# Expert rows of a mixture-of-experts layer, weighted by their slot, added into token sums in DRAM by indirect DMAs

## The chip, the cores and the metric

One core of one Trainium2 chip runs the whole kernel. The metric is the device time of one execution in microseconds, from the median of several runs. Differences of a few tenths of a percent are within what repeated runs of one kernel show.

## What is computed

An adaLN attention layer is followed by a mixture of experts, in float32. Only the second part matters here, and is cut to its core:

```python
logits = x @ gate_w.T; scores = softmax(logits)          # 2048 tokens, 32 experts
topk_w, topk_ids = top_k(scores, 4)
topk_w = topk_w / sum(topk_w)
# C = 2 * N // E = 512 slots per expert; slot = place of the token in its expert's queue
buf[e, pos] = x[token]                                   # tokens past slot 511 are dropped
act = silu(buf @ w13_gate) * (buf @ w13_up); eo = act @ w2
routed[token] += eo[e, min(pos, C - 1)] * topk_w         # four experts per token
out = x + h + routed + shared_expert(x)
```

A token whose place is past the last slot reads the row of slot 511 of its expert (the index is clipped), so that row counts for several tokens.

## The kernel before, in words

The kernel has three stages. First it loads and splits weights. Then it goes through eight batches of 256 tokens (attention, and routing two batches behind). Last comes the expert part, in steps of 128 rows each. Every step is the same work: four transposes of the rows (step_rows, line 866), twelve matmuls (step_gate_up, line 859), two transposes of the hidden rows (step_hidden) and six matmuls (step_down, line 871). Weights and inputs are split into a high and a low part, so that three float32r matmuls make one float32 product. ScalarE makes the high parts (line 1101), VectorE the low parts (line 1461).

**Order of the steps.** Eight steps of the shared expert (tiles 0 to 7) come first, then the 32 experts with two to four steps each (85 in all with this input; the number of steps of each expert is read from `meta`, steps_of, line 330), then the other eight steps of the shared expert, called the rear (line 933 for TensorE, 1546 for VectorE). Every engine has its own instruction stream, written out by hand, and waits on semaphores. Each stream is in order.

**Routing.** For each batch, choose (line 1313) takes the top four experts, place (line 1343) computes each token's slot, and POOL scatters the token's number into a slot table in DRAM, eight indirect DMAs of 128 entries per batch (scatter, line 557). After the last scatter the table is loaded, turned (line 963) and written as integers into idx_all (line 1514).

**Expert rows.** POOL gathers the 128 rows of each step from xn_scratch in DRAM into one of four xrows tiles by indirect DMAs (gather, line 606; the DMA is line 622). For that it copies the expert's four lists of row numbers (line 610) and reads three registers. ScalarE copies each step's output from PSUM into one of four orow buffers (out_rows, line 1116; named FIRST, MID1, MID2, LAST), and SP stores it into expert_rows in DRAM (store, line 418), one row per slot. SP also loads the weights of expert e+3 (load_expert, line 370), three buffers deep.

**Combining.** When all expert rows are stored, POOL gathers for each of the 16 token tiles its four slots' rows, 64 indirect DMAs (gather_slots, line 647; the DMA is line 653), into four buffers laid over the weight buffers. VectorE multiplies each by the token's weight and adds it to x_all (combine, line 1536, the operation is line 1542), one tile per rear step and the last eight after the rear. add_shared (line 1491) adds the shared expert's output of a step. SP stores each finished tile (line 475).

```python
def combine(tile, a, loads):
    dve.wait_ge(rows_c_in[a], 16 * TOPK * loads)
    for k in range(TOPK):
        add = dve.scalar_tensor_tensor(out=x_all[:, tile, :], in0=rows_c[:, a, k, :], scalar=w_all[:, tile, k:k + 1], ...)
```

**Around it.** Slots that no step computes must be defined, so 32 stores of 512 KB zero the upper half of each expert's slots early on (line 395); VectorE waits for them at the end of the first batch (line 1453). The first four tiles of the shared expert are loaded from POOL in the last batch, the next four after the scatters (shared_rows, line 551). store_xn (line 397) stores each normalised tile and waits for its landing.

## Time and profile before

| | us |
|---|---|
| median of 3 runs | 1131.91 |
| lowest and highest | 1129.4, 1135.94 |
| the profiled execution | 1134.37 |
| its span | 1132.5 |

The profile is of one execution. The span goes from its first to its last instruction; 1.9 us lie around it. PE is TensorE (PEld its weight loads), DVE VectorE, ACT ScalarE, POOL GpSimd and SP SyncE; a q behind a name is the engine's sequencer. A row of a group gives busy time in us, the mean in ns, the idle time before the operations, and what ended it. The granted clock is 1.0 for TensorE's upper level, 0.5 for the lower. DMA figures are the mean busy share of the 16 DMA engines and GB/s. The expert steps run from about 560 to 1021 us, the rear from there to about 1070.

### The profile page before, as it was taken

The numbers are of one execution on the slowest core, as the hardware profiler recorded it, in microseconds if no ns is written. First come the engines' busy times: TensorE is split into PE (matmuls) and PEld (weight loads), VectorE is DVE, ScalarE is ACT, GpSimd is POOL, SyncE is SP. The second block draws the span as 40 slices with busy tenths as digits, with TensorE's granted clock in tenths as the row PEclk, the third lists the DMA queues.
The fourth block names the chain that finished last, engine by engine and source line by source line (L and its number), as shares of the span: only waits on it lengthen the run. The fifth ranks groups of instructions, "written<-read, shape, count | busy, mean of one in ns | idle before, by whom it ended". The sixth has DMA issues, their size and how long they took to land.

```text
span 1132.5 us, 21494 instructions
## 1 busy us (share of the span) xinstructions
PE 931.8 (82%) x5221; PEld 715.4 (63%) x5222; DVE 688.4 (61%) x1478; ACT 586.1 (52%) x1477; POOL 385.3 (34%) x433
## 2 busy tenths in 40 slices
PE   5768999799998986786799899899998899897600
PEld 5546667566676764574676668677776677685500
DVE  2467788788788876643455655555455645555654
ACT  2357676658676765332255655555556546561100
POOL 3415233545546351261211121122211211206674
PEclk9969999999999998688899999999999999998955
DMA  7349200000000003134345675665656755636665
GB/s 254 129 173 399 83 1 19 11 10 20 1 20 1 20 2 75 65 68 95 112 137 203 212 257 181 220 216 189 202 185 205 250 175 180 227 112 221 199 206 172
DMA packets 74952, 155.90 MB, mean 138 GB/s; under 512 B 8792, under 2 KB 10840, under 8 KB 74896
## 3 DMA queue, kind: packets, MB, share of 16 engines
q1 hardware_dynamic: 59792, 113.54, 28.9%
q0 software_dynamic: 15104, 41.67, 13.4%
q8 instruction: 28, 0.46, 0.2%
q14 instruction: 28, 0.23, 0.1%
HBM read 107.63 MB, written 47.55 MB: 137 GB/s over the span
## 4 chain that ended last, share of the span: by engine, by line
PE 54%; DVE 11%; issue 10%; POOL 8%; ACT 6%; DMA 6%; SPq 3%; POOLq 1%; another core or an unknown queue 0%; DVEq 0%; ACTq 0%
PE psS L863 23%; PE psS L878 9%; PE psS L668 6%; POOL wbuf L653 5%; ACT probs L1057 3%; POOL rs L503 3%; PE psS L691 3%; SPq L395 2%; DMA xn_scratch<-xn 2%; PE psP L813 2%; PE psF L729 2%; PE psO L842 2%; PE psF L730 2%; PE psF L731 2%; DVE nmax L1370 2%
## 5 line engine op out<-in xcount | busy, mean ns | idle before, releaser
L863 PE MATMUL psS<-wsplit,xT_hi 128*128 (+1 forms) x808 | 263.9, 408 | 22.6 <-DVE wsplit L1461 22.3
L863 PEld LDWEIGHTS psS<-wsplit,xT_hi 128*128 128x128 f32 x808 | 147.3, 190 | 62.5 <-issue 33.7
L863 PE MATMUL psS<-wsplit,xT_lo 128*128 (+1 forms) x404 | 159.3, 394 | 0.0
L622 POOL DMA_INDIRECT xrows<-xn_scratch,idx_cur x85 | 83.9, 987 | 214.1 <-PE psS L668 117.9
L1461 DVE TENSOR_TENSOR wsplit<-wbuf,wsplit (+1 forms) x204 | 131.9, 687 | 34.0 <-ACT wsplit L1101 33.5
L878 PE MATMUL psS<-wsplit,hidT_hi 128*128 (+1 forms) x404 | 138.1, 423 | 14.7 <-DVE hidT_lo L1501 14.7
L1057 ACT ACTIVATE probs<-psS,nmax 128x256 f32<-128x256 f32 x256 | 117.8, 480 | 28.7 <-DVE nmax L1370 28.7
L1124 ACT ACTIVATE sg<-psS 128x256 f32<-128x256 f32 x101 | 38.7, 383 | 158.4 <-PE psS L863 158.4
L1101 ACT ACTIVATE wsplit<-wbuf (+1 forms) x204 | 117.6, 631 | 0.0
L1482 DVE TENSOR_TENSOR hid<-psS,sg 128x256 f32<-128x256 f32 x101 | 42.8, 423 | 109.1 <-ACT sg L1124 106.8
L1466 DVE TENSOR_TENSOR xT_lo<-psS,xT_hi 128x512 fp32r<-128x512 f32 x101 | 69.8, 691 | 50.0 <-ACT xT_hi L1106 49.9
L503 POOL TENSOR_TENSOR rs<-eps_kq,minus_half 128x16 f32<-128x16 f32 x32 | 94.4, 2949 | 2.7
L1370 DVE TENSOR_REDUCE nmax<-psS 128x4 f32<-128x1024 f32 x64 | 77.8, 1217 | 24.5 <-PE psS L691 21.2
L813 PE MATMUL psP<-ident,probs 128*128 128x128 f32 x512 | 72.8, 288 | 17.6 <-DVE xm L1249 7.7
L878 PEld LDWEIGHTS psS<-wsplit,hidT_hi 128*128 128x128 f32 x404 | 70.7, 194 | 25.4 <-issue 11.8
L863 PEld LDWEIGHTS psS<-wsplit,xT_lo 128*128 128x128 f32 x404 | 76.6, 190 | 16.0
L1120 ACT ACTIVATE orow<-psS 128x512 f32<-128x512 f32 x85 | 50.8, 598 | 65.4 <-PE psS L878 65.4
L813 PEld LDWEIGHTS psP<-ident,probs 128*128 128x128 f32 x512 | 60.3, 147 | 38.3 <-issue 30.4
L1501 DVE TENSOR_TENSOR hidT_lo<-psS,hidT_hi 128x256 fp32r<-128x256 f32 x101 | 42.5, 421 | 65.1 <-ACT hidT_hi L1138 65.1
L878 PE MATMUL psS<-wsplit,hidT_lo 128*128 (+1 forms) x202 | 81.6, 404 | 0.0
L562 POOL DMA_INDIRECT slot_table<-tok_id,scat_to x64 | 65.1, 1017 | 47.6 <-DVE scat_to L1363 29.5
L729 PE MATMUL psF<-wqkv_hi,xmT_hi 128*128 128x512 f32 x180 | 79.0, 439 | 2.8 <-DVE xmT_lo L1262 2.2
(178 smaller groups left out, 1741.0 us busy)
## 6 DMA issues: line engine op xcount, KB each, us to landing
wbuf<-in_L_ffn_w SPq DMA_DIRECT2D x32, 1024.0 KB
expert_rows<-orow SPq DMA_DIRECT2D x85, 256.0 KB, 2.5
expert_rows<-xn SPq DMA_DIRECT2D x32, 512.0 KB, 9.3
wbuf<-in_L_ffn_w SPq DMA_DIRECT2D x32, 512.0 KB
x_all<-in_x SPq DMA_DIRECT2D x8, 512.0 KB, 3.4
xn_scratch<-xn SPq DMA_DIRECT2D x16, 256.0 KB, 2.0
out_rows<-x_all SPq DMA_DIRECT2D x16, 256.0 KB, 3.1
wbuf<-in_L_cond_W_emb SPq DMA_DIRECT2D x1, 2048.0 KB, 11.5
```

Source lines behind the costliest of these rows:

```text
L503: pool.tensor_tensor(out, plus_eps[:, :], minus_half[:, 0:plus_eps.shape[1]], ALU.pow).then_inc(done, 1)
L622: pool.indirect_dma_start(out=xrows[:, c, :], out_offset=None, in_=xn_d, in_offset=bass.IndirectOffsetOnAxis(ap=idx_cur[:, c:c + 1], axis= ...
L668: last = pe.transpose(dst[:, i, 0:rows], src[:, i * width:(i + 1) * width], ident[0:rows, 0:rows])
L729: pe.matmul(dst[:, :], lhsT_hi[:, k, :], rhs_hi[:, k, :], start=(k == 0), stop=False)
L813: tr = pe.transpose(psP[:, a, c * TPB + t, :], probs[:, u % 2, a * TPB + t, c * P:(c + 1) * P], ident[:, :])
L863: mm = pe.matmul(psG1, xT, w[:, cols], start=start, stop=stop)
L878: mm = pe.matmul(psG2, hT, w[:, cols], start=start, stop=stop)
L1057: ex = act.activation(probs[:, u % 2, i, :], psS[:, u % 2, i // TPB, i % TPB, :], ACT.Exp, bias=nmax[:, u % 2, i:i + 1], accum_out=sums[:, ...
L1101: act.activation(hi, raw, ACT.Copy).then_inc(w_hi, 1)
L1370: dve.tensor_reduce(nmax[:, u % 2, :].rearrange("p (a t) -> p a t", a=HPU), psS[:, u % 2, :, :, :], AX_X, ALU.max, negate=True).then_inc(m ...
L1461: dve.tensor_tensor(lo, raw, hi, ALU.subtract).then_inc(w_split, 1)
L1466: dve.tensor_tensor(xT_lo[:, :, :], psXT, xT_hi[:, :, :], ALU.subtract).then_inc(xTs_ready, 1)
```

## The change

The slot table gets two columns, the token's number and its weight. The table starts with numbers from 2048 up (one for each slot of an expert), so that an unused slot points to a spare row. ScalarE scales each output row by the weight of its slot when it copies it to orow, and POOL adds the 128 rows into sum_rows in DRAM by one indirect DMA that accumulates. Rows of different experts may hit the same token, so the additions of one expert wait until the previous expert's have landed. The four gathers of an expert's rows are issued between the additions, two steps ahead, from lists that are kept in two sets.

A token past slot 511 needs that slot's row, unscaled. ScalarE copies the last rows of each expert (last_rows), SP stores row 127 into last_rows in DRAM. VectorE builds for each token and expert the weight of such a token (over_weights, in the shared steps), and in four rear steps TensorE multiplies these weights by the 32 last rows (over_rows).

In the rear, SP loads the sums with eight DMAs of 512 KB over the weight buffers, POOL adds them to x_all tile by tile, and VectorE adds the products of over_rows (add_over). The zero-fill covers 2560 rows (10 stores) in place of the upper half of 16384. The token weights are computed per batch (weigh, with its exp on ScalarE), and scatter waits for them and moves from unit 5 to unit 6 of a batch; the tiles of the first eight shared steps are loaded by SP. The first gathers no longer read registers.

The diff, cut, with indentation taken off:

```diff
-CHOOSE, SCATTER = {3: -2}, {5: -2}
-CHOOSE_LAST, SCATTER_LAST = {3: -2, 6: -1}, {6: -2}
+CHOOSE, CHOOSE_LAST = {3: -2}, {3: -2, 6: -1}
+EXPS, EXPS_LAST = {4: -2}, {4: -2, 7: -1}
+WEIGH = {5: -2}
+SCATTER = {6: -2}
+OV_ORDER = (0, 1, 3, 2)
+OV_STEP = 3
...
-    tab_d = nc.dram_tensor("slot_table", [E * CAP, 1], I32).ap()
-    eo_d = nc.dram_tensor("expert_rows", [E * CAP, D], F32).ap()
+    tab_d = nc.dram_tensor("slot_table", [E * CAP, 2], F32).ap()
+    sum_d = nc.dram_tensor("sum_rows", [NTOK + CAP, D], F32).ap()
...
-    sp.wait_ge(zeros_set, 2)
-    eo_cap = eo_d.rearrange("(e c p) d -> e p c d", c=CH, p=P)
-    with sp.Fori(0, E) as e:
-        sp.dma_start(eo_cap[e, :, 2:CH, :], xn[:, :, :]).then_inc(eo_zeroed, 16)
+    sp.wait_ge(zeros_set, 1)
+    sums_pairs = sum_d.rearrange("(n t p) d -> n p t d", t=2, p=P)
+    for n in range((NTOK + CAP) // (2 * P)):
+        sp.dma_start(sums_pairs[n], xn[:, :, :]).then_inc(sums_zeroed, 16)
...
-    sp.wait_ge(eo_zeroed, 16 * E)
+    sp.wait_ge(sums_zeroed, SUMS_ZEROED)
+    sp.wait_ge(v_ready, NT)
+    for c in range(CH):
+        sp.dma_start(xrows[:, c, :], xn_t[c]).then_inc(rows_shared[c], 16)
...
+    for j in range(1, SF):
+        for c in range(CH):
+            sp.wait_ge(xt_done, (j - 1) * CH + c + 1)
+            sp.dma_start(xrows[:, c, :], xn_t[j * CH + c]).then_inc(rows_shared[c], 16)
...
-    def store(step, row_tile, buf):
-        sp.wait_ge(orow_ready, step + 1)
-        sp.dma_start(eo_t[row_tile], orow[:, buf, :]).then_inc(orow_stored[buf], 16)
...
+    def store_last_row(e):
+        sp.wait_ge(last_ready, e + 1)
+        sp.dma_start(last_d[e:e + 1, :] if isinstance(e, int) else last_d[bass.ds(e, 1), :],
+                     last_row[P - 1:P, :]).then_inc(last_stored, 16)
+    def fetch(e):
+        sp.wait_ge(w_split, PIECES * (e + 2))
+        sp.wait_ge(w_loaded, 32 * (e + 3))
+        load_expert(e + WBUF)
+    fetch(0)
+    with sp.Fori(1, E - WBUF) as e:
+        fetch(e)
+        store_last_row(e - 1)
...
+    store_last_row(E - 1)
+    sp.wait_ge(last_stored, 16 * E)
+    sp.wait_ge(w_split, PIECES * (E + 2))
+    for j in range(CH):
+        sp.dma_start(last_in[j * E:(j + 1) * E, :], last_d[:, :]).then_inc(last_loaded, 16)
...
+    for buf, count in zip((FIRST, LAST, MID1, MID2), [E, E] + mids):
         sp.wait_ge(orow_stored[buf], 16 * count)
...
-        sp.wait_ge(acc_done, tile + 1)
+        sp.sem_inc(sums_complete, 1)
+    sum_pairs = sum_d.rearrange("(n t p) d -> n p t d", t=2, p=P)
+    for g in OV_ORDER:
+        for n in (2 * g, 2 * g + 1):
+            sp.dma_start(sums_in[:, 2 * n:2 * n + 2, :], sum_pairs[n]).then_inc(sums_loaded[n], 16)
+        if g < 2:
+            for i in range(2 * g, 2 * g + 2):
+                load_rows(CH + i, before_rear + (2 + i))
...
+    for i, g in enumerate(OV_ORDER):
+        for j in range(CH):
+            tile = CH * g + j
+            if tile < NT - CH + 1:
+                sp.wait_ge(over_added, CH * i + j + 1)
+                if tile >= SF * CH:
+                    sp.wait_ge(orow_ready, first_rear + (tile - SF * CH + 1))
+                store_out(tile)
+    for tile in range(NT - CH + 1, NT):
+        sp.wait_ge(over_added, NT)
+        sp.wait_ge(orow_ready, first_rear + (tile - SF * CH + 1))
+        store_out(tile)
...
     def scatter(b):
         pool_wait(scat_ready, b + 1)
+        pool_wait(w_ready, b + 1)
         for tile in range(TPB * b, TPB * b + TPB):
             for k in range(TOPK):
                 pool.indirect_dma_start(
                     out=tab_d, out_offset=bass.IndirectOffsetOnAxis(ap=scat_to[:, tile, k:k + 1], axis=0),
-                    in_=tok_id[:, tile:tile + 1], in_offset=None,
+                    in_=entry[:, tile, k, :], in_offset=None,
                     bounds_check=E * CAP - 1, oob_is_err=False).then_inc(scattered, 16)
...
+        pool.indirect_dma_start(
+            out=xrows[:, c, :], out_offset=None, in_=xn_d,
+            in_offset=bass.IndirectOffsetOnAxis(ap=rows, axis=0)).then_inc(rows_in[c], 16)
...
+    def add_rows(buf, rows):
+        pool.indirect_dma_start(
+            out=sum_d, out_offset=bass.IndirectOffsetOnAxis(ap=rows, axis=0),
+            in_=orow[:, buf, :], in_offset=None, compute_op=ALU.add).then_inc(orow_stored[buf], 16)
...
+    def copy_rows(e, half):
+        if isinstance(e, int) and e == E:
+            return
+        pool.tensor_copy(to_cur[:, half, :], rows_to[:, bass.ds(e * CH, CH)]).then_inc(idx_copied, 1)
+        width = CH if not isinstance(e, int) or e < E - 2 else 2 * (E - 1 - e)
+        if width:
+            pool.tensor_copy(from_cur[:, half, 0:width], rows_from[:, bass.ds((e + 1) * CH + 2, width)]).then_inc(idx_copied, 1)
+    def expert(e, half):
+        fixed = isinstance(e, int)
+        two_more, one_more = not fixed or e < E - 2, not fixed or e < E - 1
+        before = pool.value_load(meta[0:1, e, 0:1], min_val=SF * CH - 1, max_val=(SF + E) * CH)
+        more_steps = more_steps_of(e)
+        next_more = more_steps_of(e + 1) if one_more else None
+        following = before + more_steps
+        pool_wait(idx_copied, 2 * e + 2 if one_more else 2 * e + 1)
+        if not fixed or e:
+            pool_wait(orow_stored[LAST], 16 * e)
+        def common(tiles):
+            for c, buf in zip(range(tiles), (FIRST, MID1, MID2)):
+                pool_wait(orow_ready, before + (c + 2))
+                add_rows(buf, to_cur[:, half, c:c + 1])
+            if one_more:
+                pool_wait(xt_done, following + 3)
+                if two_more:
+                    gather(0, from_cur[:, half, 2:3])
+                extra_gathers(next_more, from_cur[:, half, 0:2])
+                pool_wait(rows_in[1], 16 * (e + 2))
+                copy_rows(e + 1, 1 - half)
+            pool_wait(orow_ready, following + 2)
+            add_rows(LAST, to_cur[:, half, tiles:tiles + 1])
+            if two_more:
+                pool_wait(xt_done, following + 4)
+                gather(1, from_cur[:, half, 3:4])
+            pool_wait(orow_stored[FIRST], 16 * (e + 1))
+            for c, buf in zip(range(1, tiles), (MID1, MID2)):
+                pool_wait(orow_stored[buf], 16 * (extra_before(pool, e, c + 1) + 1))
+        with pool.If(more_steps > 1):
+            with pool.If(more_steps > 2):
+                common(3)
+            with pool.Else():
+                common(2)
+        with pool.Else():
+            common(1)
...
+    for c in range(2):
+        pool_wait(xt_done, (SF - 1) * CH + c + 1)
+        gather(c, rows_from[:, c:c + 1])
+    copy_rows(0, 0)
+    pool_wait(xt_done, SF * CH)
+    extra_gathers(more_steps_of(0), rows_from[:, 2:CH])
+    for c in range(2):
+        pool_wait(xt_done, SF * CH + c + 1)
+        gather(c, rows_from[:, CH + c:CH + c + 1])
+    expert(0, 0)
...
+    for g in OV_ORDER:
+        for tile in range(CH * g, CH * g + CH):
+            pool_wait(sums_loaded[tile // 2], 16)
+            if SF * CH <= tile < NT - CH:
+                pool_wait(orow_ready, before + (tile - SF * CH + 2))
+            pool.tensor_tensor(x_all[:, tile, :], sums_in[:, tile, :], x_all[:, tile, :], ALU.add).then_inc(sums_added, 1)
...
+        rest(k, before + more_steps, (0, SF + 1, rows_shared) if last else (0, e + 2), w, split)
         first_product(k + 1, e + 1)
+    def over_rows(n):
+        g = OV_ORDER[n]
+        if n == 0:
+            pe.wait_ge(overT_sb, 1)
+            pe.wait_ge(last_loaded, 16 * CH)
+        else:
+            pe.wait_ge(over_added, CH * n)
+        for j, bank in enumerate(OV_BANKS):
+            rows = slice(j * E, (j + 1) * E)
+            mm = pe.matmul(bank, over_wT[rows, g, :], last_in[rows, :], start=True, stop=True)
+        mm.then_inc(over_ps, 1)
...
+            if i >= OV_STEP and i - OV_STEP < CH:
+                over_rows(i - OV_STEP)
...
+    def out_rows(k, buf, stored, column):
         act.wait_ge(g2_done, k + 1)
         wait(act, orow_stored[buf], 16 * stored)
-        act.activation(orow[:, buf, :], psG2, ACT.Copy).then_inc(orow_ready, 1)
+        act.activation(orow[:, buf, :], psG2, ACT.Copy, scale=slot_w[:, bass.ds(column, 1)]).then_inc(orow_ready, 1)
+    def last_rows(k, e):
+        act.wait_ge(g2_done, k + 1)
+        wait(act, last_stored, 16 * e)
+        act.activation(last_row[P - E:P, :], psG2[P - E:P, :], ACT.Copy).then_inc(last_ready, 1)
...
+            if buf == LAST:
+                last_rows(k_before, stored)
+            out_rows(k_before, buf, stored, column)
...
+    def weigh(b):
...
+        wait(dve, wexp_done, b + 1)
+        dve.reduce_sum(wsum[:, :], wexp[:, :, :], AX_X).then_inc(w_step, 1)
+        wait(dve, w_step, 2 * b + 1)
+        dve.reciprocal(wrec[:, :], wsum[:, :]).then_inc(w_step, 1)
+        wait(dve, w_step, 2 * b + 2)
+        dve.tensor_tensor(entry[:, tiles, :, 1], wexp[:, :, :], wrec[:, :].unsqueeze(2).to_broadcast([P, TPB, TOPK]),
+                          ALU.mult).then_inc(w_ready, 1)
+        wait(dve, w_ready, b + 1)
+        dve.scalar_tensor_tensor(out=ovw[:, tiles, :], in0=over[:, :, :], scalar=1.0 / SKIP, in1=entry[:, tiles, :, 1],
+                                 op0=ALU.mult, op1=ALU.mult).then_inc(ovw_ready, 1)
...
+        over_weights(k)
...
+            dve.tensor_copy(rows_to, psP[:, 0, 0, :]).then_inc(idx_ready, 1)
+            dve.tensor_scalar(rows_from, psP[:, 0, 0, :], float(NTOK - 1), None, ALU.min).then_inc(idx_ready, 1)
+            dve.tensor_copy(slot_w, psP[:, 0, 1, :]).then_inc(idx_ready, 1)
...
+        if OV_ORDER[n] == CH - 1:
+            dve.wait_ge(orow_ready, first_rear + CH + 1)
+        for j, bank in enumerate(OV_BANKS):
+            tile = CH * OV_ORDER[n] + j
+            dve.wait_ge(sums_added, CH * n + j + 1)
+            dve.tensor_tensor(x_all[:, tile, :], bank, x_all[:, tile, :], ALU.add).then_inc(over_added, 1)
...
             back(k + i, add=(before + i, SF * CH + i - 1) if i else None)
             if i + 1 < SR:
                 front(k + i + 1, i + 2 < SR)
-            combine(i, i % GBUF, i // GBUF + 1)
+            if i >= OV_STEP and i - OV_STEP < CH:
+                add_over(i - OV_STEP, k)
+        dve.wait_ge(over_added, NT)
         add_shared(before + SR, NT - 1)
```

## Rows read from the trace of the kernel before

**Rows 1.** The trace in windows: us, busy (count) of each engine, clock, DMA

```profile
600.00:1000.00 400.00, 372.52 (x1766) 291.60 (x1765) 220.13 (x395) 225.95 (x467) 80.77 (x102) 1.00 0.62 207
1028.00:1036.00 8.00, 0.70 (x6) 0.37 (x4) 3.65 (x6) 0.98 (x2) 6.53 (x8) 0.81 0.81 268
1036.00:1070.00 34.00, 27.88 (x124) 21.90 (x124) 27.75 (x46) 6.62 (x15) 23.78 (x27) 0.94 0.69 204
1070.00:1133.00 63.00, 2.93 (x6) 1.82 (x6) 29.23 (x40) 0.00 (x0) 38.24 (x43) 0.50 0.64 190
```

**Rows 2.** The chain of waits from 1010 to 1133 us, shares by line

```profile
by line: POOL wbuf L653 43.8%; issue 29.6%; PE psS L863 4.6%; POOL slot_cur L650 3.8%; DMA wbuf<-expert_rows,slot_cur 3.4%; PE psS L878 2.8%; DVE x_all L1542 2.5%; POOLq L150 2.0%; DMA expert_rows<-orow 1.7%; PE psS L668 1.1%; ACT orow L112
```

**Rows 3.** Groups by line from 1024 us on: busy, mean ns, idle

```profile
L653 POOL DMA_INDIRECT wbuf<-expert_rows,slot_cur x64 | 67.2, 1051 | 27.4 <-issue 17.2 <-POOL slot_cur L650 10.2
L1542 DVE SCALAR_TENSOR_TENSOR x_all<-wbuf,w_all,x_all 128x512 f32<-128x512 f32 (+1 forms) x64 | 48.4, 756 | 41.5 <-DMA wbuf<-expert_rows,slot_cur 36.6 <-DVE x_all L1542 1.1
...
L1495 DVE TENSOR_TENSOR x_all<-psS,x_all 128x512 f32<-128x512 f32 x8 | 5.5, 684 | 0.0
```

**Rows 4.** Timeline at the loop's end: start, duration, operation, [idle before]

```profile
1010.60 0.73 PE L863 MATMUL psS<-wsplit,xT_hi 128*128 128x512 f32 x2
...
1020.34 0.73 PE L863 MATMUL psS<-wsplit,xT_hi 128*128 128x512 f32 x2
...
1021.60 0.42 DVE L1501 TENSOR_TENSOR hidT_lo<-psS,hidT_hi 128x256 fp32r<-128x256 f32 x1 [1.31 <-ACT hidT_hi L1138]
...
1130.08 0.34 SPq L475 DMA_DIRECT2D out_rows<-x_all  x1
```

**Rows 5.** Chain at 131 us; timeline and a group of POOL

```profile
131.76 1.08 PE psS L691 x16
...
118.49 1.04 POOL L573 COPY wbuf<-wbuf 128x1024 f32<-128x1024 f32 x1 [7.95 <-PE psO L842]
...
L503 POOL TENSOR_TENSOR rs<-eps_kq,minus_half 128x16 f32<-128x16 f32 x25 | 73.8, 2954 | 2.1
```

**Rows 6.** DMA: line 622's landings; queues and the stores, 600 to 1000 us

```profile
DMA to landing us min/median/max: 3.1/3.6/7.7
...
q1 hardware_dynamic: 33584, 63.45, 44.9%
q0 software_dynamic: 5953, 19.47, 17.3%
...
expert_rows<-orow SPq DMA_DIRECT2D x73, 256.0 KB, 2.5
```

**Rows 7.** Timeline of POOL at one expert, and at the first gathers

```profile
791.83 0.19 POOL L610 COPY idx_cur<-idx_all 128x4 int32 x1 [3.64 <-DMA xrows<-xn_scratch,idx_cur]
795.51 0.97 POOL L622 DMA_INDIRECT xrows<-xn_scratch,idx_cur  x1 [3.50 <-issue]
796.79 0.95 POOL L622 DMA_INDIRECT xrows<-xn_scratch,idx_cur  x1 [0.30 <-issue]
...
549.38 1.03 POOL L622 DMA_INDIRECT xrows<-xn_scratch,idx_cur  x1 [1.89 <-issue]
```

**Rows 8.** Waits, 600 to 1000 us; timeline of ScalarE at one expert

```profile
PE psS L863 <- DVE wsplit L1461: 22.3, 18, 1.2
...
788.56 0.38 ACT L1124 ACTIVATE sg<-psS 128x256 f32<-128x256 f32 x1 [0.43 <-PE psS L863]
```

**Rows 9.** Chain of waits ahead of the loop; timeline of TensorE there

```profile
486.13 16.55 DMA xn_scratch<-xn
...
511.23 12.46 DMA xrows<-xn_scratch
...
552.76 1.12 PE L668 MATMUL psS<-ident,xrows 128*128 128x128 f32 x4 [4.87 <-DMA xrows<-xn_scratch,idx_cur]
```

**Rows 10.** Timeline of VectorE at 120 us; a group, 100 to 480

```profile
120.57 0.49 DVE L1211 TENSOR_SCALAR xs<-x_all,rsx 128x512 f32<-128x512 f32 x1 [3.55 <-DMA expert_rows<-xn]
...
L1338 DVE TENSOR_REDUCE mask<-onehot 128x64 f32<-128x256 f32 x7 | 4.3, 611 | 0.2
```

More of the change, by code:

```diff
@@ new lines, in _ @@
+            for c in range(2):
[8 more added lines that the diff above has]
+            expert(0, 0)
+            with pool.Fori(0, (E - 4) // 2) as pair:
+                expert(pair * 2 + 1, 1)
+                expert(pair * 2 + 2, 0)
@@ L1066, in probs_read @@
                     wait(act, pT_ps, UNITS * b + u + 1)
+                    if stage == FIRST_B and u == 1:
+                        act.wait_ge(table_cleared, 16)
                     if u % 2:
@@ L1090, in body @@
                         input_square(b + 2, XSQ[u][1])
+                    for at, off in (EXPS_LAST if stage == LAST_B else EXPS).items():
+                        if u == at and exists(off, stage):
+                            weights_exp(b + off)
                     if stage == LAST_B and u < PIECES:
@@ L1445, in body @@
                             small_read(kind, b + off, t, bank)
+                    for at, off in WEIGH.items():
+                        if u == at and exists(off, stage):
+                            weigh(b + off)
                     sums_of(u - 1)
@@ L1606, in _ @@
                 expert(e, False)
-            dve.wait_ge(w_ready, 1)
             dve.wait_ge(orow_ready, SF * CH)
             rear()
-            with dve.Fori(SR // GBUF, NT // GBUF) as i:
-                for a in range(GBUF):
-                    combine(GBUF * i + a, a, i + 1)
 _INS = ["x", "cond_2048", "L0_cond_W_emb", "L0_cond_b_emb", "L0_cond_g_norm", "L0_cond_W_qkv", "L0_cond_g_q", "L0_cond_g_k",
```

292 lines of the change are left out of this document (131 added, 161 removed).

## The prediction, made before the changed kernel was run

> **What bounds the kernel now.** I read the page first, where TensorE is the busiest engine by far; that is a mean over stages. So I went on to the windows by stage, the chain, and the timeline at the two ends of the expert loop. In the expert loop (600 to 1000 us) it is busy 372.5 of 400 us at full clock. From 1028 us on it is not: 0.7 of 8 us, 27.9 of 34, and 2.9 of the last 63 [rows 1]. The chain of waits from 1010 us on lies 43.8% on the slot gathers of line 653 and 29.6% on issue [rows 2]: 64 indirect DMAs, each 1.05 us of POOL, sit behind one another, and VectorE's 64 additions of 0.76 us wait 36.6 us for them [rows 3]. So the end of this kernel is POOL's: 64 gathers from 1024 us on, after which come one landing, four additions and a store. The change puts this work into the expert loop, where POOL is busy 80.8 of 400 us [rows 1].
>
> **The sum** is made against the profiled execution: span 1132.5 us, 1134.4 us in all, 2.5 above the median of 1131.91.
>
> **The tail.** The first rear step's hidT_lo is at 1021.6; the span ends 110.9 us after it [rows 4]. Without the gathers the eight rear steps follow TensorE's period. Two steps take 9.74 us (1010.60 to 1020.34), so 4.87 each [rows 4]. Four of the steps get four more matmuls (32 rows by 512 columns on four row groups). Sixteen of 256 columns took 1.08 us [rows 5], so four of 512 are 0.54. VectorE's share in such a step is four additions of 0.68 [rows 3] beside 2.2 us of old work, 4.9 us, where it now does 3.1 us of combining beside the same work; that does not lengthen the period. Seven periods are 3 x 4.87 + 4 x 5.41 = 36.3 us. Transposes 0.4, step_down 1.4 (the usual six matmuls), the last addition 0.7 and the last store, 2.4 us from issue to the end of the span [rows 4], make 41.2. I add 2.8 for the lower granted clock that TensorE shows when it has stood (0.81 from 1028 to 1036 us [rows 1]) and for sums that come a little late: 44.0. The tail gives 66.9 us.
>
> Do the sums come in time? The last addition in DRAM can be issued about 1021.5; with its landing (below) the sums are complete at 1028. Eight loads of 512 KB follow. At 250 GB/s (the loop's mean is 207 [rows 6]) they take 17 us, the first pair landing at 1032. POOL then adds 16 tiles of 128x512. No row shows such an addition. A POOL copy of 1024 columns took 1.04 us [rows 5], so the floor is 0.52; the ceiling, from POOL's dearest row in this kernel (2.95 us for a power [rows 5]), is 47 us for all. I take 1.04, two inputs at the copy's rate: 16.6 us, done by 1049. VectorE first asks at 1039, for four tiles. The Trainium skill (GPSIMD Engine Reference, the comparison with VectorE) puts a POOL tensor_tensor add at 4.5 us for 2048 columns, which would be 1.1 us here and changes the sum by 1 us.
>
> **The landing of an addition** is what decides the loop. No row shows one. It reads 128 rows of 2 KB from DRAM as the gather does (3.1 to 7.7, median 3.6) and writes them as the store does (2.5) [rows 6]. Bounds: 2.5 below, and 16.55 above, the worst landing of a 256 KB store [rows 9]. I take the sum of the medians, 6.1. The order on POOL is: last tile's addition of expert e, one gather, registers, wait for that addition, first tile's addition of e+1, gather, copies, last tile's addition of e+1. From first addition to last one goes 1.27 per DMA issue [rows 7]: addition, gather, 0.7 extra gather, 0.7 extra addition, and about 1 us of copies, 5.3 us. So additions pace the loop at landing + 5.3 us per expert against 14.6 us now (400 us for 73 stores [rows 6] is 5.48 per step, and 85 steps for 32 experts are 2.66 per expert). The landing may grow to 9.3 us before it costs anything on average.
>
> **POOL's own time.** Now one copy and three register loads take 3.7 us before the first gather (791.83 to 795.51) [rows 7], and each DMA 1.27. The change has about the same loads, 5.4 DMAs (85 gathers and 85 additions for 32 experts), two copies: 3.7 + 6.9 + 1 = 11.6 us, in 14.6. A two-step expert has 11 us and needs about 9.8 (one gather and one addition less). It fits, by little. I take 0 and keep 0 to 0.8 us per expert (25 us).
>
> **DMA engines.** 74 gathers are 17.3% of them over 400 us, the stores' part of the hardware queue is 19.1 of 63.45 MB, 13.5% [rows 6]. An addition that costs a gather and a store adds 17 points to 62%: no bound. The Trainium skill (Collectives: The Full Stack, the section on ReduceScatter) says that an adding DMA needs two source reads and halves the rate. By that rule the additions take 27% instead of 13.5%, and the share is 76%.
>
> **ScalarE.** Each expert gets a copy of 32 partitions by 512 columns ahead of the last tile's output, about 0.5 us. ScalarE feeds the weight splits, for which TensorE waits 22.3 us in 18 pieces of 1.2 [rows 8], the two-step experts. Before its next silu ScalarE idles 0.43 us there [rows 8], which absorbs most; 0.1 us for 18 experts is 2 us, and without that cover 9. The scale by the slot's weight rides on an activation that is there. The 85 stores that SP loses cost nothing now, and give nothing.
>
> **The middle.** TensorE waits for two loads. Tiles 4 to 7 of the shared expert land 12.46 us after issue at 511.23 from POOL's queue, behind a weight load [rows 9]; on SP they go ahead of it. They can't be issued earlier, because SP still sits in store_xn (the first of its two landings takes 16.55 us [rows 9]). Little moves before 518 us in any queue, so I take 3 us, between 0 and 9.5. The first expert gather goes out 1.9 us after the copy [rows 7]; without the register loads it is some 3.5 us earlier, against a wait of 4.87 [rows 9]. Lost: over_weights, three operations of up to 0.6 us [rows 10] per shared step, hidden behind TensorE except beside weight splits, 1.5 us. Net -5. The scatters now wait for w_ready too, and are moved to unit 6, behind product_rs and input_rs; behind them stands the op product's product_rs, which has a unit to spare.
>
> **The front.** The zero-fill shrinks from 32 to 10 stores; VectorE waits 3.55 us for it at 120.57 [rows 10], and that goes: -3.5. In the attention batches weigh adds four operations of about 0.2 us on VectorE and one exp on ScalarE per batch, less one cast: 0 to 5 us, I take 1.5.
>
> Sum: -66.9 + 2 - 5 - 3.5 + 1.5 = -71.9, so 1134.4 - 71.9 = 1062.5 on this execution, 1060 from the median. **I predict 1061 us.**
>
> **The rivals.**
> A. The forecast: 1061, itself 1048 to 1074. Chance 0.57.
> B. POOL's queue or the landing paces some experts. For: 11.6 of 14.6 us is an average, weight bursts fill the engines, and gathers there took up to 7.7 us. Against: gathers run two steps ahead, so a lag of one step is borne. TensorE waits 0.5 to 1.2 us per expert, 15 to 37 us more: about 1086. Chance 0.21.
> C. The rear waits for the sums (POOL additions at 2 us, or loads slowed by output stores): VectorE, in order, stalls with TensorE behind it; 16 more us, 1077. Chance 0.10.
> D. Slower. One mechanism: the first tile's addition of e+1 can't be issued before the last of e has landed. Each us of landing above 9.3 costs 31 us over the loop, so the 72 us are gone at 9.3 + 2.3 = 11.6 us; at 13 us the kernel takes 1175. For: a store beside a weight load took 16.55 us [rows 9]. Against: no gather took over 7.7 us [rows 6]. Chance 0.09.
> E. The time only moves: the tail is cut but loop and rear give all of it back, 1132. It needs a landing within 0.2 us of 11.6, or B and C at their ceilings. Chance 0.03.
>
> About 0.5%, 5.7 us, is what a measurement of this kernel can tell from no change. A, B and C are faster: 0.88; E is the same: 0.03; D is slower: 0.09. The range 1046 to 1104 holds A, C and most of B, some 0.84.
>
> **What would show it.** Right: slot gathers gone, TensorE busy to within 6 us of the end, the stretch from the first rear hidT_lo to the end at 44 us; expert loop at 5.5 us per step; additions landing in 5 to 8 us. B: TensorE waits for xrows gathers, or ScalarE's orow for an addition. C: VectorE's additions in the rear waiting on POOL or on the sums' loads. D: POOL's first addition always waiting for the previous landing, over 9.3 us. Wrong altogether: a landing over 12 us, or a rear period over 7 us.

## The result, and the profile after

The changed kernel takes **1122.59 us** (median of 5 runs, 1119.21 to 1123.49) where the kernel before took 1133.61 (5 runs beside it): ratio 0.9902, 95% interval 0.9878 to 0.9926. It is 1% faster. I had predicted 1061 us and a range of 1046 to 1104, so the sign was right and the size was not: 72 us were forecast, 11 came.

The profiled run has a span of 1121.8 us. Here is the stretch of the expert loop in the windows view, to be set beside the first of [rows 1] (columns: length, busy us and count of PE, PEld, DVE, ACT, POOL, granted clock, DMA share, GB/s):

```profile
600.00:1000.00 400.00, 337.91 (x1505) 257.81 (x1506) 182.44 (x331) 203.71 (x413) 169.84 (x175) 0.96 0.69 177
```

In 400 us TensorE issues 1505 matmuls, not 1766. Two things make that up. It is idle 62.1 us instead of 27.5, which is 34.6 us; and a matmul takes 337.91 / 1505 = 0.2245 us instead of 0.2109, which is 20.5 us over 1505 of them, at a granted clock of 0.96 instead of 1.00. By itself a clock of 0.96 over 400 us explains about 16 of these 20.5 us; I can't assign the rest. Together the two are the 55 us that 261 missing matmuls cost at the old rate.

Next the two ends of the loop in the timeline (start, duration, operation, idle before it), which answer to [rows 9] and [rows 4]:

```profile
537.12 1.11 PE L728 MATMUL psS<-ident,xrows 128*128 128x128 f32 x4 [4.25 <-DMA xrows<-xn_scratch,probsT]
...
1076.73 0.42 DVE L1643 TENSOR_TENSOR hidT_lo<-psS,hidT_hi 128x256 fp32r<-128x256 f32 x1 [2.51 <-ACT hidT_hi L1240]
...
1086.53 19.94 POOL L721 TENSOR_TENSOR x_all<-wbuf,x_all 128x512 f32<-128x512 f32 x16 [7.79 <-DMA wbuf<-sum_rows]
```

The first wait for an expert's rows ends at 537.12 us (552.76 before), the first rear hidT_lo is at 1076.73 (1021.60), the span ends at 1121.8 (1132.5). So the three stretches read: up to the loop 15.6 us shorter; the loop 539.6 us instead of 468.8, 70.8 longer; the tail 45.1 instead of 110.9, 65.8 shorter. 15.6 + 65.8 - 70.8 = 10.6, the change of the span (10.7) within rounding. The tail's gain was real, and the expert loop gave it back.

The waits of TensorE and of ScalarE and GpSimd in the loop, 600 to 1000 us for the first two lines and 560 to 1050 for the others (waiting line, released by, us in total, times, longest):

```profile
PE psS L728 <- DMA xrows<-xn_scratch,from_cur: 45.6, 20, 3.7
PE psS L923 <- DVE wsplit L1589: 14.1, 12, 1.6
...
POOL sum_rows L634 <- ACT orow L1214: 178.9, 56, 6.1
...
ACT kq_sb L1220 <- issue: 49.6, 24, 2.6
```

Before the change no wait of TensorE in this stretch ended with gathered rows; the DMA's landing now ends 45.6 us of its idle time. (The name kq_sb in the last row stands for the tile that holds the copy of an expert's last rows.) The timeline of GpSimd at two experts of two tiles shows why:

```profile
788.56 1.56 POOL L634 DMA_INDIRECT sum_rows<-orow,to_cur  x1 [3.34 <-ACT orow L1214]
790.42 1.01 POOL L629 DMA_INDIRECT xrows<-xn_scratch,from_cur  x1 [0.30 <-issue]
...
795.69 1.58 POOL L634 DMA_INDIRECT sum_rows<-orow,to_cur  x1 [3.94 <-PE psS L728]
797.58 1.01 POOL L629 DMA_INDIRECT xrows<-xn_scratch,from_cur  x1 [0.30 <-issue]
801.94 1.56 POOL L634 DMA_INDIRECT sum_rows<-orow,to_cur  x1 [3.35 <-issue]
803.80 1.00 POOL L629 DMA_INDIRECT xrows<-xn_scratch,from_cur  x1 [0.30 <-issue]
```

and TensorE behind it:

```profile
810.81 0.66 PE L728 MATMUL psS<-ident,xrows 128*128 128x128 f32 x4 [2.81 <-DMA xrows<-xn_scratch,from_cur]
```

TensorE had emptied the buffer of the first tile at 795.6 (its transposes start at 794.95). The gather into it goes out at 803.80, 8.2 us later. Ahead of it in the queue stand the last tile's addition of one expert (795.69), the gather of the second tile (797.58), then 3.35 us in which three register values are loaded and landings are awaited, then the first tile's addition of the next expert (801.94). The gather lands at 810.8, and TensorE has stood for 2.81 us. The landing itself was a long one, 7.0 us; over 560 to 1050 us the median of the gathers is 4.5 us, where it was 3.6 before the change.

The additions themselves, by the answer for their line (how long each DMA issue holds GpSimd; from issue to landing):

```profile
L634 POOL DMA_INDIRECT sum_rows<-orow,to_cur x85: 1538/1577/2000, 553.2 to 1077.2; - x85
...
DMA to landing us min/median/max: 4.4/5.0/8.9
```

### The profile page after: what moved, and what is told of

The parts are those of the page before. It is cut to its first block and busy times, and to the rows that moved or that the text cites. A ratio compares the mean times of both kernels' runs of the same rounds, so it can differ in the third digit from the quotient of the medians.

```text
span 1121.8 us, 21016 instructions
## 1 busy us (share of the span) xinstructions
PE 956.3 (85%) x5258; PEld 722.3 (64%) x5259; DVE 660.5 (59%) x1478; ACT 605.3 (54%) x1515; POOL 463.6 (41%) x478
## 5 line engine op out<-in xcount | busy, mean ns | idle before, releaser
L923 PE MATMUL psS<-wsplit,xT_hi 128*128 (+1 forms) x808 | 267.9, 413 | 18.5 <-DVE wsplit L1589 16.9
L634 POOL DMA_INDIRECT sum_rows<-orow,to_cur x85 | 134.6, 1584 | 285.0 <-ACT orow L1214 198.9
L923 PEld LDWEIGHTS psS<-wsplit,xT_hi 128*128 128x128 f32 x808 | 149.9, 194 | 60.4 <-issue 27.7
L938 PE MATMUL psS<-wsplit,hidT_hi 128*128 (+1 forms) x404 | 142.7, 436 | 2.0 <-DVE hidT_lo L1643 1.9
L728 PE MATMUL psS<-ident,xrows 128*128 128x128 f32 x404 | 66.4, 289 | 57.4 <-DMA xrows<-xn_scratch,from_cur 51.6
L728 PEld LDWEIGHTS psS<-ident,xrows 128*128 128x128 f32 x404 | 47.0, 144 | 87.9 <-DMA xrows<-xn_scratch,from_cur 64.3
L1493 DVE TENSOR_REDUCE nmax<-psS 128x4 f32<-128x1024 f32 x64 | 77.9, 1218 | 25.5 <-PE psS L751 25.5
L1199 ACT ACTIVATE xT_hi<-psS 128x512 fp32r<-128x512 f32 x101 | 60.5, 599 | 55.1 <-PE psS L728 53.1
L629 POOL DMA_INDIRECT xrows<-xn_scratch,from_cur x79 | 78.6, 995 | 24.1 <-issue 23.5
L923 PEld LDWEIGHTS psS<-wsplit,xT_lo 128*128 128x128 f32 x404 | 77.7, 192 | 16.6
L589 POOL DMA_INDIRECT slot_table<-entry,scat_to x64 | 64.0, 999 | 50.7 <-DVE entry L1483 32.4
## 6 DMA issues: line engine op xcount, KB each, us to landing
wbuf<-in_L_ffn_w SPq DMA_DIRECT2D x32, 512.0 KB, 8.1
sum_rows<-xn SPq DMA_DIRECT2D x10, 512.0 KB, 10.8
x_all<-in_x SPq DMA_DIRECT2D x8, 512.0 KB, 3.5
wbuf<-sum_rows SPq DMA_DIRECT2D x8, 512.0 KB, 7.8
```

What stands on the lines that cost most here:

```text
L629: pool.indirect_dma_start(out=xrows[:, c, :], out_offset=None, in_=xn_d, in_offset=bass.IndirectOffsetOnAxis(ap=rows, axis=0)).then_inc(ro ...
L634: pool.indirect_dma_start(out=sum_d, out_offset=bass.IndirectOffsetOnAxis(ap=rows, axis=0), in_=orow[:, buf, :], in_offset=None, compute_o ...
L728: last = pe.transpose(dst[:, i, 0:rows], src[:, i * width:(i + 1) * width], ident[0:rows, 0:rows])
L923: mm = pe.matmul(psG1, xT, w[:, cols], start=start, stop=stop)
L938: mm = pe.matmul(psG2, hT, w[:, cols], start=start, stop=stop)
L1493: dve.tensor_reduce(nmax[:, u % 2, :].rearrange("p (a t) -> p a t", a=HPU), psS[:, u % 2, :, :, :], AX_X, ALU.max, negate=True).then_inc(m ...
```

## The experiments

There are three theories. **Q**, the queue: the gather of a first tile is late because of what stands ahead of it on GpSimd. **S**, ScalarE: its third register load and the copy of the last row delay hidT_hi and the weight splits. **M**, the memory: adding DMAs load the DMA engines, so that everything lands later. For each run below stand the median, the ratio to the kernel before with its interval, and the loop (from the end of the first wait for expert rows to the first rear hidT_lo, in the profiled run). The tail was 44.4 to 45.3 us in all of them and the loop's start between 533.8 and 540.2, so the loop tells the story. The runs were made in four groups (the first four, the next four, then three and three), each with its own runs of the kernel before; between groups the ratios compare more safely than the medians.

**Gathers first**

```
-  add first and middle tiles; gather(0); extra gathers; copies
+  add all of these but the last; gather(0); extra gathers
+  wait for the last landing; add that one; copies
-  add LAST; gather(1)
+  gather(1); add LAST
```

The last landing is the previous expert's. In an expert of more than two tiles the first addition, and with it this wait, still stands ahead of gather(0).

> On GpSimd alone, the two gathers of expert e+2 and the extra gathers of e+1 are put ahead of the addition that they stood behind, and the wait for the previous expert's last addition stands with the first addition, behind the gather. Nothing is left out. The changed kernel takes 1122.6 us, and its TensorE waits some 60 us for gathered rows in the expert loop. Theory Q (the gather of a first tile is late because it stands in GpSimd's queue behind register loads, a landing and an addition of 1.6 us): these waits go, 1060 to 1075 us, expert loop (TensorE's first wait for gathered rows to the first rear hidT_lo, 539.6 us in the changed kernel) 480 to 492 us. Theory S (ScalarE's extra register load and the copy of the last row, some 2 us per expert on the way to hidT_hi, are what the loop lost): the waits for rows go, but the time only falls by 0 to 15 us, 1108 to 1122. Theory M (the adding DMAs load the DMA engines so that everything lands later): no change within 5 us.

1097.15 us, 0.9666 (0.9634 to 0.9698), loop 516.4. Half of what Q promised. TensorE's wait for rows in 600 to 1000 us fell from 45.6 to 14.1 us, but its wait for weight splits rose:

```profile
PE psS L928 <- DVE wsplit L1594: 22.9, 16, 1.6
PE psS L733 <- DMA xrows<-xn_scratch,from_cur: 14.1, 11, 3.6
```

So the order of the queue was a cause, and behind it stood a second one. M is out as the only cause: the same additions were made. S, which allowed 15 us at most, is out as the only cause too.

**ScalarE lighter**

```
-  before_steps = load(e - 1); back(.., LAST) at the head of expert e
+  back(.., LAST) at the end of expert e, column from its own more_steps
-  last_rows(..); store_last_row(..)
```

The load in the first line came with the change, and the cut diff does not show it. The edit does more than drop it: the two loads of steps_of, with which each pass begins, stood ahead of the last output of the expert before, and now stand behind it. What the kernel leaves out is the copy of the last rows and its store.

> ScalarE no longer loads the register with the previous expert's number of steps (its loop is turned so that the last output of an expert belongs to that expert's own pass), and the copy of an expert's last row and its store are left out: what is left out is the capture of the rows for assignments over capacity, in their place zeros are added. GpSimd is as in the changed kernel. Theory S: 31 experts x 1.5 to 2 us, 1060 to 1075 us. Theory Q: TensorE then waits longer for the gathers instead; outputs and so additions are earlier by up to 1.5 us, so 5 to 20 us are left, 1102 to 1118. Theory M: as Q or less.

1107.59 us, 0.975 (0.9712 to 0.9789), loop 523.4. As Q said: TensorE still waits 44.6 us for rows in 600 to 1000 us. Alone, ScalarE's work is no more than a quarter of the loop's loss (16.2 of 70.8 us).

**Plain writes**

```
-  indirect DMA with compute_op = add
+  indirect DMA without it
```

> The indirect DMA of the expert rows writes without adding: what is left out is the addition, so a token's sum is the last row written. Order and waits are those of the changed kernel. It prices what the adding itself costs. If the 1.58 us that GpSimd needs to issue an addition (a gather takes 1.0) and the landing of 5.0 us come from adding: issue 1.0, landing 3.5 to 4 us. Theory Q: two or three issues 0.58 us shorter and one landing 1.3 us shorter per expert ahead of the gather: 25 to 60 us, 1065 to 1095 us. Theory M: the software queue's share of the DMA engines falls from 40% to 31%, and all of the 50 us come back. Theory S: under 10 us.

1089.67 us, 0.9617 (0.9594 to 0.964), loop 504.4. The issue, by the answer for the line, and the landing, by the DMA view of 560 to 1050 us (count, median us):

```profile
L634 POOL DMA_INDIRECT sum_rows<-orow,to_cur x85: 958/990/1455, 553.0 to 1042.3; - x85
```

```profile
sum_rows<-orow,to_cur POOLq DMA_INDIRECT x83, 2.8
```

Without adding, the issue holds GpSimd 0.99 us instead of 1.58, and the landing takes 2.8 us (median, 560 to 1050 us) instead of 4.9. TensorE's wait for rows fell to 7.8 us. The gathers landed in 3.7 us (median) instead of 4.5. This fits Q and, in part, M: it cannot tell them apart while the queue is late.

**Two tables of sums**

```
-  wait(LAST landed) ahead of the expert's first addition
+  odd experts add into odd_rows; wait(LAST landed) behind gather(0)
```

> Odd experts add into a second table of sums in DRAM (zeroed by ten more stores at the start; it is not read, so what is left out is the odd experts' rows in the output). The landing of the previous expert's last addition is then only waited for after the gather of the first tile. The order of the DMAs in the queue is unchanged. Theory Q with the landing as its larger part: 25 to 45 us off, 1078 to 1098 us; with issue times and register loads as its larger part: 5 to 20 us off, 1103 to 1118. Theories S and M: under 5 us.

1114.38 us, 0.9818 (0.9775 to 0.9862), loop 534.2. Only 8 us: the landing of the previous expert's last addition is the smaller part of what holds the gather up. Rows: 34.9 us of waits instead of 45.6.

**Gathers first and ScalarE's loop turned**, nothing left out, then the same without the last row, and with its copy behind hidT_hi.

> The gathers ahead of the additions (as in the first experiment, 1097 us) and, besides, ScalarE's loop turned so that the last output of an expert is made in that expert's own pass, which drops one of its three register loads. Nothing is left out. Theory Q+S (the gather in the queue cost some 35 us of waits; ScalarE's extra load and the last row's copy are a second delay that shows once the gathers are there, the load being 1 of about 2.2 us idle and 0.6 of copy): a third to a half of ScalarE's part comes back, 1075 to 1088 us. Theory Q alone (ScalarE's delay is covered): 1095 to 1099 us.

> As the one before, and the copy and store of an expert's last row are left out too (what is left out: the rows for assignments over capacity, zeros are added for them). Theory Q+S: 0.6 us of ScalarE per expert more, 10 to 18 us below the one before, 1062 to 1078 us; what then remains against my forecast of 1061 is what adding costs in the DMA engines. Theory Q alone: within 3 us of the one before.

```
+  hidT_hi; last_rows(..)          (TensorE waits for last_ready)
```

> Gathers ahead, ScalarE's loop turned, and the last row is copied after hidT_hi instead of before the output; TensorE waits for that copy before it writes the bank again. Nothing is left out. Theory Q+S: the copy is off the way to hidT_hi, but still ahead of the weight splits (0.6 us), so between the two before: 1064 to 1082 us. Theory Q alone: as the gathers alone, 1095 to 1099.

1081.02 us, 0.9489 (0.9431 to 0.9548), loop 498.9; 1081.55 us, 0.9501 (0.9442 to 0.956), loop 496.0; 1082.54 us, 0.9503 (0.9443 to 0.9562), loop 498.9. The turned loop gives 16 us on top of the gathers (20 by the ratios). Leaving the copy out, or putting it later, gives nothing here: what costs is the register loads ahead of the last output, not the 0.59 us copy that I had priced. What is left shows in GpSimd's timeline of the first of these runs:

```profile
785.71 1.56 POOL L634 DMA_INDIRECT sum_rows<-orow,to_cur  x1 [1.08 <-ACT orow L1219]
793.21 1.01 POOL L629 DMA_INDIRECT xrows<-xn_scratch,from_cur  x1 [5.94 <-issue]
```

**More zeros.** As many zero stores at the start as before the change.

```
+  22 more stores of 512 KB of zeros to a scratch tensor
```

> The changed kernel with 22 more zero stores of 512 KB to a scratch tensor, so that as many bytes are zeroed as before the change (32 stores). Nothing is left out. It says what the smaller zero-fill gave. If all of the front's gain of 5.4 us (the xs operation at 115.17 us instead of 120.57) comes from it and is kept to the end: 1126 to 1129 us. If the gain is absorbed on the way: 1121 to 1124 us.

1121.48 us, 0.984 (0.9778 to 0.9901), loop 545.0. The wait at the xs operation came back (it starts at 119.82 instead of 115.17), and the time did not; the expert loop even begins at 535.25 instead of 537.12. The front's gain is absorbed on the way: it is worth nothing that these runs can tell.

**The landing awaited later, then fewer loads.**

```
-  at the end of expert e: wait(FIRST of e landed)
+  ahead of the first addition of e + 1, behind its gather(0)
```

> Gathers ahead and ScalarE's loop turned (1081 us), and besides, GpSimd no longer waits at the end of an expert for the landing of that expert's first addition, but ahead of the next expert's first addition, behind the gather. Nothing is left out. In the profile of the kernel with 1081 us GpSimd sat 5.9 us between an expert's last addition at 785.71 and the next gather at 793.21, for which TensorE then waited 4.1 us. Theory Q: 1.5 to 3 us of such a pause are the landing; the 26 us of waits for rows in the loop fall to 10 or less, 1065 to 1074 us. Theory L (the pause is the register loads alone): within 3 us of 1081.

```
-  before, more_steps = load, load          (every expert)
+  before, more_steps = following + 1, next_more   (second of a pair)
```

> As the one before, and of each pair of experts in GpSimd's loop the second takes two of its three register values over from the first instead of loading them. Nothing is left out. Theory Q: 0 to 5 us below the one before. Theory L: 2 us less of pause in every second expert, 8 to 15 us below the one before.

1058.20 us, 0.9334 (0.931 to 0.9359), loop 474.4, and 1052.65 us, 0.93 (0.9275 to 0.9326), loop 470.6. The pause of 5.9 us was mostly the landing of the first addition, which GpSimd sat out behind the last: at the same place in the order the first of these two kernels pauses for 1.33 us.

```profile
777.69 1.56 POOL L634 DMA_INDIRECT sum_rows<-orow,to_cur  x1 [1.10 <-ACT orow L1219]
780.58 1.37 POOL L629 DMA_INDIRECT xrows<-xn_scratch,from_cur  x1 [1.33 <-issue]
```

I had missed that wait in all my sums. Moving it was worth 23 us by the medians, 18 by the ratios and 24.5 of the loop, more than I expected. The two loads less took another 5.6 us (1055.9 to 1060.7 against 1052.0 to 1055.5, no overlap, though the intervals of the two ratios overlap). This last version beats both kernels, by 7% and by 6%, and its loop of 470.6 us is about as long as before the change (468.8). It is called the fastest version below. Its windows and waits, 600 to 1000 us:

```profile
600.00:1000.00 400.00, 373.78 (x1770) 292.05 (x1771) 215.95 (x391) 244.90 (x492) 202.41 (x200) 1.00 0.73 200
```

```profile
PE psS L929 <- DVE wsplit L1592: 19.8, 16, 1.3
PE psS L944 <- DVE hidT_lo L1646: 2.8, 3, 1.7
PE psS L734 <- DMA xrows<-xn_scratch,from_cur: 1.7, 2, 1.0
```

1770 matmuls in 400 us at full clock, against 1766 in [rows 1], and 1.7 us of waits for rows.

**Turned, with plain writes.**

> Gathers ahead and ScalarE's loop turned (1081 us), with plain writes in place of additions; what is left out is the adding, a token's sum is the last row written. It prices the adding once the queue's order is mended. Theory Q: the rest of the waits for rows goes, 1060 to 1068 us, which is my forecast of 1061 without what the adding costs. Theory M (the adding loads the DMA engines whatever the order): 1045 to 1055.

1065.01 us, 0.942 (0.9382 to 0.9458), loop 480.4; TensorE still waits 13.9 us for rows (560 to 1000 us). The wait for the first landing is still at the end of the expert in this kernel, which may be why. The time is Q's, not M's.

**What was still open**: whether ScalarE's loop is a delay of its own, and what adding costs once nothing is late.

> The changed kernel with ScalarE's loop turned and nothing else: one register load of three less per expert on ScalarE, the copy of the last row kept. Nothing is left out. The run without load and without copy took 1107.6 us, and beside the gathers ahead the copy was worth nothing (1081.6 against 1081.0). If the load alone is ScalarE's delay: 1105 to 1110 us. If the copy counts where the gathers are late: 1112 to 1118 us.

> All three edits on GpSimd (gathers ahead of the additions, the first addition's landing awaited one expert later, two register loads less in every second expert), ScalarE's loop as in the changed kernel. Nothing is left out. With ScalarE's loop turned too it took 1052.7 us. If the two engines' delays add up: 1068 to 1072 us, 16 to 20 us more (31 experts at 0.5 to 0.65 us). If ScalarE's load is only felt because GpSimd's queue has no slack: 1052 to 1058 us. If it is the next bound: over 1075 us.

> The fastest version (1052.7 us) with plain writes in place of additions; what is left out is the adding. TensorE there waits only 1.7 us for rows, and the adding raised the DMA engines' share from 57% to 73%. Theory Q: nothing waits for an addition any more, within 3 us, 1050 to 1056 us. Theory M (the adding also slows weights and rows): 1040 to 1048 us.

Turned alone: 1115.01 us, 0.9844 (0.9787 to 0.9901), loop 526.1. Without the copy it was 1107.59; the two runs' times overlap (1107 to 1119 and 1101 to 1110), so whether the copy counts where the gathers are late stays open. Turning the loop alone gives 7.6 us by the medians; the ratio's interval just overlaps that of the changed kernel. GpSimd alone: 1099.06 us, 0.9713 (0.966 to 0.9766), loop 512.0. The fastest with plain writes: 1044.89 us, 0.9237 (0.9203 to 0.9271), loop 461.2.

The run with GpSimd alone is the telling one. All three edits on GpSimd give no more than the gathers alone (1097), and turning ScalarE's loop on top is then worth 46 us, where alone it is worth 8. So the gains don't add up: 23.5 us from GpSimd and 8 from ScalarE apart, 70 together. Each delay hides behind the other. The profile of GpSimd alone, 600 to 1000 us, windows and then waits:

```profile
600.00:1000.00 400.00, 364.21 (x1604) 278.19 (x1605) 191.71 (x355) 215.93 (x446) 184.29 (x186) 0.95 0.71 188
```

```profile
PE psS L929 <- DVE wsplit L1595: 25.4, 16, 1.6
...
PE psS L734 <- DMA xrows<-xn_scratch,from_cur: 0.7, 2, 0.4
```

The waits for rows are gone and the loop is still 41 us longer than in the fastest version. Only 9.6 us per 400 are idle time (35.8 against 26.2). The rest is slower matmuls: one takes 0.2271 us instead of 0.2112, 25.5 us over 1604. A granted clock of 0.95 instead of 1.00 over 400 us explains 20 of them. What comes before a fall of the clock is seen at 1008 us, in the timeline and in windows of 2 us:

```profile
1006.59 0.44 PE L734 MATMUL psS<-ident,hid 128*128 128x128 f32 x2 [0.35 <-DVE hid L1630]
1008.62 0.72 PE L929 MATMUL psS<-wsplit,xT_hi 128*128 x2 [1.59 <-DVE wsplit L1595]
1009.18 0.56 PE L929 MATMUL psS<-wsplit,xT_lo 128*128 x1
1009.54 1.06 PE L929 MATMUL psS<-wsplit,xT_hi 128*128 x2
```

```profile
1008.00:1010.00 2.00, 1.38 (x5) 1.13 (x6) 1.87 (x4) 0.69 (x2) 1.70 (x2) 0.81 0.57 129
1010.00:1012.00 2.00, 2.00 (x6) 1.62 (x5) 0.00 (x0) 0.00 (x0) 1.70 (x4) 0.50 0.52 164
1012.00:1014.00 2.00, 2.00 (x11) 1.59 (x11) 0.33 (x1) 0.69 (x2) 0.35 (x3) 0.84 0.78 103
```

TensorE stood 0.35 us for hid and 1.59 for a weight split, and then ran at 0.50 of its clock, 1.2 instead of 2.4 GHz, for some 3 us. From 600 to 1000 us of this run TensorE waited sixteen times for a weight split, 1.51 to 1.64 us each, and after twelve of these waits the clock fell at once, for 3 to 4 us. In the kernel before and in the fastest version the same waits lasted 1.2 to 1.3 us at most and the granted clock was 1.00 in the whole stretch. In the changed kernel the clock fell nine times, after eight of the waits for rows (1.88 to 3.65 us) and one of 1.59 us for a weight split. Not every wait is followed by this: around 810 us in the changed kernel, after 2.81 us, the clock stayed at 1.00. What decides between the two the runs don't show.

Why register loads on ScalarE reach TensorE is seen in the pause ahead of the copy of the last rows, line 1226; the output, hidT_hi and the first weight splits come behind it. First GpSimd alone, then the fastest version, 600 to 1000 us:

```profile
ACT kq_sb L1226 <- DMA wbuf<-in_L_ffn_w: 27.3, 14, 2.3
ACT kq_sb L1226 <- issue: 18.9, 9, 2.5
```

```profile
ACT kq_sb L1226 <- PE psS L944: 23.5, 27, 0.9
```

The first row names a landing of weights, but the pause is never under 1.77 us in that run, whatever ended it by the trace (28 pauses, 560 to 1000 us, 1.98 on average). In the turned loop it is 0.92 at most and ends with TensorE's own output. In the kernel before, where the pass's two loads stand at this place and not three, it is 1.01 to 1.16:

```profile
785.70 0.60 ACT L1120 ACTIVATE orow<-psS 128x512 f32<-128x512 f32 x1 [1.15 <-PE psS L878]
```

So by my estimate the added load is worth about 0.6 us of the 1.1 per expert that turning takes off this path (1.77 less 1.15), and most of the rest comes from the two other loads, which now stand behind it. No run takes the added load away and leaves the other two where they were.

Adding, once nothing is late, costs 7.8 us (1052.65 against 1044.89; the intervals of the two ratios, 0.9275 to 0.9326 and 0.9203 to 0.9271, don't touch). This lies in M's range, so what adding costs is real but small. It need not be the DMA engines' load: the plain write also holds GpSimd for a shorter time and lands sooner, 3.1 us against 7.5 (medians), and it is on these landings that ScalarE waits for a free orow buffer. The waits of ScalarE, 600 to 1000 us, of the fastest version and of the same with plain writes:

```profile
ACT orow L1220 <- DMA sum_rows<-orow,to_cur: 35.7, 16, 3.9
```

```profile
ACT orow L1220 <- DMA sum_rows<-orow,to_cur: 2.8, 2, 1.4
```

Which of these paths takes the 7.8 us no run separates. The queues' shares, 600 to 1000 us, of the fastest version and of the same with plain writes:

```profile
q0 software_dynamic: 16208, 37.79, 41.8%
```

```profile
q0 software_dynamic: 11760, 38.54, 27.5%
```

## Why the prediction was wrong

**The tail** was right: 44.0 us predicted, 45.1 measured, 66.9 us to be gained and 65.8 gained. The additions of GpSimd took 1.25 us each, between my 1.04 and a ceiling of 2.95, and the 1.1 us that follow from the Trainium skill (GPSIMD Engine Reference, the comparison with VectorE) are nearer than my row was. They were hidden all the same: from 1076 us on no wait of VectorE ended with one. The seven periods of the rear took 39.3 us (hidT_lo from 1076.73 to 1116.0), where I had 36.3 and 2.8 of allowance.

**The landing of an addition** was taken at 6.1 and was 5.0 (4.4 to 8.9), under the 9.3 us that the prediction allowed. So rival D did not come true. The landing did delay gathers, but by the place at which it was awaited, which the term did not ask.

**The step that failed** is "POOL's own time", with the cost of 0 that I took, and the sentence against rival B, "gathers run two steps ahead, so a lag of one step is borne". I had compared the sum of GpSimd's work in an expert (11.6 us) with an expert's length (14.6), and thereby asked whether it keeps up, not when a gather leaves. I had written down the order of the queue and used it for the additions alone. Placed in time, the gather for a buffer emptied at 795.6 left at 803.80 with a landing of 7 us to come, 15.2 us in all. A two-step expert is 11.5 us long in the kernel before, from one wait for its weight splits to the next:

```profile
780.30 0.72 PE L863 MATMUL psS<-wsplit,xT_hi 128*128 x2 [1.23 <-DVE wsplit L1461]
791.81 0.74 PE L863 MATMUL psS<-wsplit,xT_hi 128*128 x2 [1.23 <-DVE wsplit L1461]
```

There is no slack in it for that. And one wait in that order, for the first addition's landing at the end of the expert, I left out of the sum; moving it was worth 18 to 23 us.

The size of the issue was off too: 1.27 us taken from the gathers, 1.58 + 0.3 measured. With 2.66 additions per expert this is 1.6 us more, which brings 11.6 to 13.2; in a two-step expert it brings 9.8 to 11.0, of 11.5. (My 5.4 DMAs per expert were 5.3, 170 for 32 experts, which is 0.1 us.)

**ScalarE** was costed at 2 us for the copy of the last row. Beside mended gathers the copy costs nothing that could be measured. The register loads ahead of it, two old ones and a new one that I did not name for ScalarE at all, are what the term should have held: taking all three off the path to hidT_hi is worth 8 us alone and 46 once GpSimd is mended. How much of this is the new load alone is an estimate above, not a run.

**Rival B** named the right place and the right sign ("TensorE waits for xrows gathers") with a chance of 0.21, but at 15 to 37 us; the loop lost 70.8. Two things can be behind the difference: ScalarE's loads, and the granted clock, which I had held at 1.00 for the loop. Of 55 us lost per 400, 20.5 are slower matmuls, some 16 of them the clock.

**The middle and front.** I took -5 and -3.5 + 1.5. The wait of 10.3 us for the shared rows at 523.73 in the kernel before is gone altogether. The xn stores landed in 2.3 us at most this time, and the tiles are loaded from SP; no run separates the two. The wait for the first expert gather stayed, 4.25 us against 4.87, though I had it leave 3.5 us earlier. The front's 5.4 us at the xs operation were measured and are worth nothing. The rest of the 15.6 us, some 4.7, I can't assign; between runs the loop's start varies by 6 us.

**The DMA engines.** I had 79% (or 76% by the rule of the Trainium skill, Collectives: The Full Stack, the section on ReduceScatter, that an adding DMA reads two sources); in the changed kernel they are at 69%, in the fastest version at 73%. The two rows above agree with the rule in direction, and roughly in its factor of two: about the same 71 gathers and 74 writes take 27.5% plain and 41.8% with adding. The gathers' share, at the price of [rows 6], is 16.6%, so by this estimate the writes take 10.9% and 25.2%, a factor of 2.3.

## What to carry to other kernels

When work is moved into the queue of an engine with time to spare, place every instruction of one period in time, waits and register loads among them, and ask when the instruction that frees the critical engine leaves, not whether the sum fits. In an in-order queue put first what another engine will wait for (the gather), and last what only waits for a landing. Where two engines are both late by a little, mending one shows only part of the gain (23.5 or 8 us here), and mending both shows all (70).

## What the runs showed of the hardware

- An indirect DMA that adds holds GpSimd 1.58 us per issue for 128 rows; a gather takes 1.01 and a plain write of the same rows 0.99. Its landing took 5.0 us (median) against 2.8 for the plain write in the changed kernel's order, and 7.5 against 3.1 in the fastest version's.
- A register load in an engine's stream is not free: two GpSimd loads less per pair of experts, with nothing else changed, took the time from 1058.2 to 1052.65 us. On ScalarE the pause at the head of an expert was at least 1.77 us with three loads there, 1.01 to 1.16 with two and 0.92 at most with none.
- Short waits of TensorE can cost more than their length: in the run with GpSimd alone mended, 9.6 us of extra idle time in 400 came with 25.5 us of slower matmuls, at a granted clock of 0.95. Twelve of its sixteen waits of 1.51 to 1.64 us were followed by 3 to 4 us at the lower level.
